# A graph transformer's node stages: typed products divided around two tiles' relation products, and output types loaded during transposes

### Which function is being tuned?

```python
def gt_layer(x, src, dst, ntype, etype, ...):
    k = typed_linear(x, ntype, Wk).reshape(n, H, HS)     # y = x @ W[type of the node]
    q = typed_linear(x, ntype, Wq).reshape(n, H, HS)
    v = typed_linear(x, ntype, Wv).reshape(n, H, HS)
    k_j, q_i, v_j = (k[src], q[dst], v[src])
    kw = rel_apply(k_j, etype, Watt)                     # per head and relation: 16x16 matrix
    a = (kw * q_i).sum(-1) * pri[:, etype].T / SQRT_D
    ...                                                  # softmax over the edges of each dst
    m = rel_apply(v_j, etype, Wmsg)
    agg = jax.ops.segment_sum(alpha[..., None] * m, dst, num_segments=n)
    out = jax.nn.silu(typed_linear(agg.reshape(n, HID), ntype, Wa))
    al = jax.nn.sigmoid(skip[ntype])[:, None]
    out = out * al + x * (1.0 - al)
    ...                                                  # layer norm, gain, shift
```

### What does the change do?

On TensorE `typed` becomes two functions. `keys_and_values` stays between the relation products of tiles 0 and 1 and gives the types' registers to `queries`, which stands between tiles 1 and 2, with a semaphore of its own. In the second node stage the aggregates' transposes move from ahead of the third relation product to ahead of the fourth, the output products from ahead of the fourth to behind it, and the types for the output products are loaded between the transposes of `flipped`. ScalarE's copies follow this order, and its gates move into the next iteration, behind the copy of the transposed embeddings. In the second node stage GpSimd stores a tile's queries ahead of its lines. Two semaphores of the preparation (`s_zeros` and `s_stats_ready`) become one that counts to two.

```diff
@@ -395,7 +394,8 @@
 
         s_et = sem("embedding_transposed")
         s_etc = sem("embedding_copied")
-        s_kv = sem("keys_values_queries_ready")
+        s_kv = sem("keys_values_ready")
+        s_q = sem("queries_ready")
         s_kvs = sem("keys_values_copied")
         s_kt = sem("keys_values_transposed")
         s_kvc = sem("transposed_keys_values_copied")
@@ -746,8 +746,8 @@
                     for t in range(ROWS_AHEAD):
                         last_row_gathered(t)
                     for t in range(TILES_N):
+                        query_stored(l, t)
                         line_stored(l, t)
-                        query_stored(l, t)
                         if t + ROWS_AHEAD < TILES_N:
                             last_row_gathered(t + ROWS_AHEAD)
                 for j in range(BT):
@@ -805,7 +805,7 @@
                     pe.wait_ge(s_etc, (l + 1) * NBATCH + embedded_before)
                 transposed(agg, s_at)
 
-            def outputs(l, b, typed_before=0):
+            def outputs(l, b, typed_before=0, types=None):
                 n = l * NBATCH + b
                 pe.wait_ge(s_atc, n + 1)
                 if n > 0:
@@ -813,8 +813,9 @@
                 if typed_before:
                     pe.wait_ge(s_qc, (l + 1) * NBATCH + typed_before)
                 for j in range(BT):
+                    w = types[j] if types else ds(type_of(b, j), 1)
                     mm = pe.matmul(bank(3, P, j * HID, (j + 1) * HID), agg_t[:, j * P:(j + 1) * P],
-                                   weights[:, ds(type_of(b, j), 1), 3, :].rearrange("p o d -> p (o d)"), start=True, stop=True)
+                                   weights[:, w, 3, :].rearrange("p o d -> p (o d)"), start=True, stop=True)
                 mm.then_inc(s_y, 1)
 
             def embedded(l, b):
@@ -828,28 +829,43 @@
                     pe.wait_ge(s_etc, n)
                 transposed(emb[:, b * BT:(b + 1) * BT, :], s_et)
 
-            def typed(l, b):
+            def typed_product(b, j, w, k):
+                return pe.matmul(bank(1 + k, P, j * P, (j + 1) * P), emb_t[:, j * P:(j + 1) * P], weights[:, w, k, :].rearrange("p o d -> p (o d)"),
+                                 start=True, stop=True)
+
+            def keys_and_values(l, b):
                 n = l * NBATCH + b
                 pe.wait_ge(s_etc, n + 1)
                 if n > 0:
                     pe.wait_ge(s_kvc, n)
+                types = []
+                for j in range(BT):
+                    types.append(ds(type_of(b, j), 1))
+                    for k in range(2):
+                        mm = typed_product(b, j, types[j], k)
+                mm.then_inc(s_kv, 1)
+                return types
+
+            def queries(l, b, types):
+                n = l * NBATCH + b
+                if n > 0:
                     pe.wait_ge(s_qc, n)
                 if l > 0:
                     pe.wait_ge(s_ye, min(b + 2, NBATCH))
                 for j in range(BT):
-                    part = slice(j * P, (j + 1) * P)
-                    w = ds(type_of(b, j), 1)
-                    for k in range(3):
-                        mm = pe.matmul(bank(1 + k, P, j * P, (j + 1) * P), emb_t[:, part], weights[:, w, k, :].rearrange("p o d -> p (o d)"),
-                                       start=True, stop=True)
-                mm.then_inc(s_kv, 1)
-
-            def flipped(l, b):
+                    mm = typed_product(b, j, types[j], 2)
+                mm.then_inc(s_q, 1)
+
+            def flipped(l, b, types_of=None):
                 pe.wait_ge(s_kvs, l * NBATCH + b + 1)
+                types = []
                 for k in range(2):
                     for j in range(BT):
                         mm = pe.transpose(bank(1 + k, P, j * P, (j + 1) * P), kv_s[:, k, j * P:(j + 1) * P], ident[:, :])
+                        if types_of is not None and j % 2:
+                            types.append(ds(type_of(types_of, len(types)), 1))
                 mm.then_inc(s_kt, 1)
+                return types
 
             def related(l, b, j):
                 n = l * NBATCH + b
@@ -871,7 +887,7 @@
                 pe.wait_ge(s_chunk, 1)
                 pe.wait_ge(s_slot, 1)
                 embedded(0, 0)
-                typed(0, 0)
+                queries(0, 0, keys_and_values(0, 0))
                 flipped(0, 0)
                 pe.wait_ge(s_codes, 1)
                 for b in range(NBATCH):
@@ -879,8 +895,10 @@
                         embedded(0, b + 1)
                     related(0, b, 0)
                     if b + 1 < NBATCH:
-                        typed(0, b + 1)
+                        types = keys_and_values(0, b + 1)
                     related(0, b, 1)
+                    if b + 1 < NBATCH:
+                        queries(0, b + 1, types)
                     related(0, b, 2)
                     if b + 1 < NBATCH:
                         flipped(0, b + 1)
@@ -896,7 +914,7 @@
                     aggregates(o, b)
                     outputs(o, b)
                 embedded(l, 0)
-                typed(l, 0)
+                queries(l, 0, keys_and_values(l, 0))
                 flipped(l, 0)
                 aggregates(o, 2, 1)
                 outputs(o, 2, 1)
@@ -905,16 +923,18 @@
                         embedded(l, b + 1)
                     related(l, b, 0)
                     if b + 1 < NBATCH:
-                        typed(l, b + 1)
+                        types = keys_and_values(l, b + 1)
                     related(l, b, 1)
+                    if b + 1 < NBATCH:
+                        queries(l, b + 1, types)
+                    related(l, b, 2)
+                    if b + 1 < NBATCH:
+                        out_types = flipped(l, b + 1, b + 3 if b + 3 < NBATCH else None)
                     if b + 3 < NBATCH:
                         aggregates(o, b + 3, b + 2)
-                    related(l, b, 2)
-                    if b + 1 < NBATCH:
-                        flipped(l, b + 1)
+                    related(l, b, 3)
                     if b + 3 < NBATCH:
-                        outputs(o, b + 3, b + 2)
-                    related(l, b, 3)
+                        outputs(o, b + 3, b + 2, out_types)
 
             def head_stage():
                 o = LAYERS - 1
@@ -1056,15 +1076,19 @@
                 n = l * NBATCH + b
                 act.wait_ge(s_et, n + 1)
                 if n > 0:
-                    act.wait_ge(s_kv, n)
+                    act.wait_ge(s_q, n)
                 act.activation(emb_t[:, :], ps[:, 0, 0:BN], copy).then_inc(s_etc, 1)
 
-            def typed(l, b):
+            def keys_and_values(l, b):
                 n = l * NBATCH + b
                 act.wait_ge(s_kv, n + 1)
                 if n > 0:
                     act.wait_ge(s_kt, n)
                 act.activation(kv_s[:, :, :], ps[:, 1:3, :], copy).then_inc(s_kvs, 1)
+
+            def queries(l, b):
+                n = l * NBATCH + b
+                act.wait_ge(s_q, n + 1)
                 if n == 0:
                     act.wait_ge(s_marks_out, 16)
                 act.activation(q_all[:, b * BT:(b + 1) * BT, :].rearrange("p t d -> p (t d)"), ps[:, 3, 0:BN], copy).then_inc(s_qc, 1)
@@ -1103,15 +1127,18 @@
 
             def first_nodes_stage():
                 embedded(0, 0)
-                typed(0, 0)
+                keys_and_values(0, 0)
+                queries(0, 0)
                 flipped(0, 0)
                 for b in range(NBATCH):
                     if b + 1 < NBATCH:
                         embedded(0, b + 1)
                     lines_copied(0, b, 0)
                     if b + 1 < NBATCH:
-                        typed(0, b + 1)
+                        keys_and_values(0, b + 1)
                     lines_copied(0, b, 1)
+                    if b + 1 < NBATCH:
+                        queries(0, b + 1)
                     lines_copied(0, b, 2)
                     if b + 1 < NBATCH:
                         flipped(0, b + 1)
@@ -1126,26 +1153,29 @@
                 gates(o, 1)
                 embedded(l, 0)
                 rooted(o, 1)
-                typed(l, 0)
+                keys_and_values(l, 0)
+                queries(l, 0)
                 flipped(l, 0)
                 aggregates(o, 2)
                 gates(o, 2)
                 for b in range(NBATCH):
                     if b + 1 < NBATCH:
                         embedded(l, b + 1)
+                    if 0 < b < NBATCH - 2:
+                        gates(o, b + 2)
                     lines_copied(l, b, 0)
                     if b + 1 < NBATCH:
-                        typed(l, b + 1)
+                        keys_and_values(l, b + 1)
                     lines_copied(l, b, 1)
                     if b + 2 < NBATCH:
                         rooted(o, b + 2)
-                    if b + 3 < NBATCH:
-                        aggregates(o, b + 3)
+                    if b + 1 < NBATCH:
+                        queries(l, b + 1)
```

(9 more changed lines are left out.)

### What did one profiled run look like?

How to read it: one execution, slowest core, us unless ns; L and a number is a source line. 1 busy time by engine, 2 the same in 40 slices (tenths; PEclk the granted TensorE clock), 3 DMA queues, 4 the chain that set the end, 5 groups by cost and what they waited for, 6 DMA issues and landing times.

```text
span 2575.0 us, 45080 instructions
## 1 busy us (share of the span) xinstructions
PE 1619.9 (63%) x9429; PEld 1386.4 (54%) x9429; DVE 1635.8 (64%) x4076; ACT 963.6 (37%) x1604; POOL 1794.8 (70%) x1865
## 2 busy tenths in 40 slices
PE   1553566766666666766577276776666666667654
PEld 0442556655655555656455265665565555556543
DVE  6334566767666666767445476676766666767645
ACT  0332333434343333334255243343333433434333
POOL 4645777777777777777444677777777777777654
PEclk9986676667677776667689577666666777766655
DMA  5855888888888888888255688888888888888640
GB/s 144 237 214 191 245 243 242 252 241 250 238 244 246 251 241 248 239 245 234 77 184 210 192 257 239 243 255 241 248 242 245 250 245 245 246 236 253 186 90 22
DMA packets 622798, 569.86 MB, mean 221 GB/s; under 512 B 92846, under 2 KB 548862, under 8 KB 616199
## 3 DMA queue, kind: packets, MB, share of 16 engines
q0 software_dynamic: 91520, 269.32, 35.0%
q1 hardware_dynamic: 274962, 165.48, 22.5%
q10 hardware_dynamic: 256064, 132.72, 17.8%
HBM read 390.90 MB, written 191.20 MB: 226 GB/s over the span
## 4 chain that ended last, share of the span: by engine, by line
POOL 49%; issue 21%; PE 14%; DMA 7%; DVE 5%; ACT 2%; SPq 2%; POOLq 1%; ACTq 0%; DVEq 0%
POOL big L730 46%; PE ps L1001 5%; DMA big<-line_table,slot_idx 4%; PE ps L865 2%; PE ps L843 2%; PE ps L816 1%; POOL x_slots L675 1%; DVE big L1458 1%; DVE big L1639 1%; PE ps L793 1%; DVE big L1685 1%; PE ps L955 1%; PE ps L851 0%; SPq L599 0%; POOL line_table L681 0%
## 5 line engine op out<-in xcount | busy, mean ns | idle before, releaser
L730 POOL DMA_INDIRECT big<-line_table,slot_idx x1568 | 1509.0, 962 | 495.9 <-issue 467.5
L1001 PE MATMUL ps<-big 128*128 128x136 f32 x3136 | 609.9, 379 | 307.6 <-DVE big L1685 260.5
L1001 PEld LDWEIGHTS ps<-big 128*128 128x128 f32 x3136 | 592.0, 283 | 331.7 <-issue 331.7
L955 PE MATMUL ps<-big,small 128*128 128x128 f32 x3136 | 571.6, 340 | 122.2 <-DMA big<-q_table 71.8
L955 PEld LDWEIGHTS ps<-big,small 128*128 128x128 f32 x3136 | 498.2, 242 | 144.0 <-issue 111.7
L1639 DVE TENSOR_TENSOR big<-big,ps 128x512 f32<-128x512 f32 x392 | 267.7, 683 | 446.8 <-DMA big<-line_table,slot_idx 408.5
L1229 ACT ACTIVATE small<-ps 128x408 f32<-128x408 f32 x588 | 264.7, 471 | 686.6 <-PE ps L1001 648.1
L1641 DVE TENSOR_REDUCE small<-big 128x32 f32<-128x512 f32 x392 | 269.0, 686 | 13.5
L1185 ACT ACTIVATE small<-small,part_minus 128x1024 f32<-128x1024 bf16 x196 | 223.7, 1141 | 112.9 <-ACT small L1215 62.8
L1630 DVE TENSOR_TENSOR big<-iota_row,cols 128x512 f32<-128x512 f32 x392 | 246.1, 690 | 0.1
L1685 DVE TENSOR_TENSOR big<-big,ps 128x512 f32<-128x512 f32 x392 | 242.2, 680 | 6.0 <-ACT small L1209 6.0
(11 more groups left out here) (223 smaller groups left out, 1586.5 us busy)
## 6 DMA issues: line engine op xcount, KB each, us to landing
big<-q_table SPq DMA_DIRECT2D x1274, 64.0 KB
row_table<-small ACTq DMA_DIRECT2D x196, 408.0 KB
small<-rel_rows SPq DMA_DIRECT2D x98, 512.0 KB
row_table<-small ACTq DMA_DIRECT2D x98, 272.0 KB
big<-line_table,slot_idx POOLq DMA_INDIRECT x1568
big<-q_table ACTq DMA_DIRECT2D x294, 64.0 KB
small<-reset_rows SPq DMA_DIRECT2D x196, 64.0 KB
small<-small SPq DMA_DIRECT2D x196, 8.5 KB
```

The costliest lines, as they stand in the source:

```text
L730: pool.indirect_dma_start(out=lines[:, e.b, t, :], out_offset=None, in_=line_table, in_offset=bass.IndirectOffsetOnAxis(ap=slot_idx[e.b][: ...
L955: mm = pe.matmul(bank(j % 2, P, t % QT * P, (t % QT + 1) * P), spread[:, t, :], window[e.u][:, t, :], start=True, stop=True)
L1001: mm = pe.matmul(bank(2 + (UNITS * e.r + unit) % BANKS, P, at, at + SUMS), hot[e.u][:, t, :], lines[:, e.b, t, AT_SUMS:LINE], start=True, ...
```

### How long did it take before?

| | before |
|---|---|
| median of 3 runs | 2575.22 us (2572.52 to 2575.48) |
| profiled execution: its own time | 2576.82 us |
| profiled execution: span | 2575.0 us |
| PE busy | 1619.9 us (63%) |
| PEld busy | 1386.4 us (54%) |
| DVE busy | 1635.8 us (64%) |
| ACT busy | 963.6 us (37%) |
| POOL busy | 1794.8 us (70%) |
| mean granted clock of TensorE | 0.713 of full speed |

### What did the forecast say?

The prediction placed the effect in the two node stages, where TensorE and the two copying engines take turns. Its terms, 17 + 5 = 22 us less 3 us for unseen waits, gave 2556 us, 8 times in 10 between 2547 and 2568.

### Faster or slower?

The kernel now needs 0.61% less time.

The changed kernel takes 2560.99 us (median of 5 runs, 2556.67 to 2562.72) against 2575.48 us for the kernel before in the same comparison (5 runs, 2572.52 to 2578.36): ratio 0.9939, 95% interval 0.9928 to 0.9951. The profiled execution took 2562.72 us, its span is 2560.9 us.

What follows compares the result with a forecast made beforehand.

Steps and rivals of the forecast that it cites:

- 17 us for the second node stage: Second node stage: 3.5 us for each of five iterations and about 2 us for two, 21 us, less 4 us.
- Aggregates out of the way: Second node stage: relation product ahead of the aggregates' transposes, which wait for VectorE, saves about 1.4 to 2 us per iteration.
- Output products: Second node stage: gaps of about 0.3 us before each type close with types loaded during transposes, some 1 us for four.
- Queries out from between the first and second relation product: Typed products: the queries' third, about 1.3 us, now runs while the second relation product's lines are copied.
- The two iterations without output products: Second node stage: the two iterations without output products save about 2 us.
- The 4 us taken off for type loads less hidden and for the gate ahead of a line copy: Second node stage: 4 us off for type loads less hidden in keys and values and the gate before ScalarE's line copy.
- First node stage: First node stage: only GpSimd's wait, 3.08 us per iteration, can be won; four iterations at 1.2 us give 5 us.
- The way to the other side, TensorE's lower clock in denser work: Denser work brings TensorE's lower clock, costing about 7 us an iteration, ending near 2595 us; held unlikely, slower 0.04.

### Why the prediction came out as it did

The main cause of the 14.5 us (2575.48 to 2560.99 us, ratio 0.9939, interval 0.9928 to 0.9951) is a shorter iteration of the second node stage, 14.92 instead of 17.95 us. TensorE no longer waits for VectorE's aggregates between the second and third relation product (these two now start 2.66 us apart instead of 4.56), and the output products no longer lie, with a type load before each, between the third and fourth (3.70 us instead of 4.70). That stage is 18.3 us shorter in the trace. The other 4 us went to the first node stage (+1.7) and to the edge stages, which the change doesn't touch (+0.9 and +1.5, no more than they differ between kernels here).

The new order on TensorE (aggregates' transposes ahead of the fourth relation product, output products behind it) doesn't bring this by itself. With it alone the kernel took 2586.6 us, ratio 1.0045; with the queries apart alone 2568.87 us, ratio 0.9974; with both and the store order but types loaded in the output products 2565.5 us, 0.9966; with everything but the queries apart 2574.42 us, 0.9995. Added up, the first two would leave a loss of 0.2%. Together they gain 0.34% (1.2 us of it by the store order, read from the traces and not run by itself), because queries and output products share a PSUM bank. Kept with the queries, keys and values wait until ScalarE's gate, the activation that reads the output products, has emptied it (2.90 us without work on TensorE before them), and apart they don't (0.54 us). The Trainium skill, in Perfetto Trace Analysis, Optimizing Tensor Performance, says that independent groups of matmuls should rotate through different PSUM banks, so that one group's eviction overlaps the next one's matmuls. By that rule the keys and values, in banks of their own, should pass the gate, and the two traces agree (0.54 against 2.90 us idle).

Point by point:

- The time: 2556 us was forecast, between 2547 and 2568, and 2560.99 was measured. Direction and range held, but in part by luck: the forecast of 17 us for the second node stage stands beside 18.3, and 2.9 of these came from the stage's start and end, which the sum left out, while three of its terms failed (the queries' 1.3 us an iteration, 2 us for two iterations, 5 us for the first node stage).
- Aggregates out of the way, forecast 1.4 to 2 us an iteration: right, 1.9 us. That VectorE's aggregates, and not the line copy, ended that wait was read rightly from the timeline.
- Output products, forecast about 1 us for four closed gaps: the size of the iteration's gain was right, 1.0 us, but the way was only partly seen. The loads moved into the transposes cost 1.05 us there; without the early loads the iteration is 2.6 us longer, as the output products now stand ahead of the next embeddings.
- Queries out from between the first and second relation product, forecast 1.3 us by a third of the matmuls' time: this step failed. That span went from 6.04 to 5.91 us. Two things ate the gain. A third of the matmuls isn't a third of the time where each tile's type must be loaded first: keys and values of a tile took 0.71 us and started 0.9 to 1.5 us apart, and from their first start to the second relation product it is still 4.23 us, where it was 4.97 with the queries, so 0.7 us was saved. And they start 1.68 us into the span instead of 1.08, since in the new order the output products push the embeddings and their copy back; that took 0.6 us. With the types of keys, values and queries fixed to a constant the span fell to 3.53 us, and the kernel to 2539.58 us, ratio 0.9832, so the loads of the types are what fills it. What the queries' move is worth lies elsewhere: without it the span is 9.05 us.
- The two iterations without output products, forecast some 2 us together: this step failed as well, they took 29.6 us instead of 29.4. In the first of them a relation product fell to the lower clock (2.09 us instead of 1.15), and the transposes of the embeddings waited 1.07 us for VectorE.
- The stage's start and end, put at nothing: 1.7 and 1.2 us. At the start, the transposes of the first keys and values no longer wait for their copy (1.11 us before), because it now runs beside the queries' matmuls. At the end, no queries are stored any more behind the last lines, as a tile's queries now go ahead of its lines (from the last store of lines to the first gather of the edge stage 5.36 us instead of 6.58).
- The 4 us taken off for type loads less hidden and for the gate ahead of a line copy: the first was the right worry. The gate's place cost nothing that shows, as the second relation product waits for keys and values; only with the types fixed did it wait for that copy, 0.40 us.
- First node stage, forecast 5 us: this step failed too. It lost 1.7 us in the profiled execution. The three kernels with queries beside keys and values began the first edge stage at 229.22, 229.99 and 229.18, the three with queries apart and types loaded at 230.95, 229.80 and 228.19: no gain shows. An iteration there got 0.6 us shorter where TensorE kept its higher clock (13.82 against 14.43 us), half of the 1.2 forecast, but in each of these three one or two relation products between 170 and 205 us took 1.67 to 2.09 us instead of 1.15, and in none of the three with queries beside keys and values did one there. That GpSimd's stores were near, so that only its wait of 3.08 us an iteration could be won, was read rightly: with the types fixed TensorE's iteration fell to 11.00 us, GpSimd's stores ran without a wait, 12.0 us for a batch, and the stage ended at 221.15, 8.1 us earlier than before the change.
- The way to the other side, TensorE's lower clock in denser work: it didn't come in the second node stage, where the mean granted clock from 1303 to 1396 was 0.93 before and 0.96 after, and 0.76 with the new order alone, whose iterations are the longest (20.42 us). Over 72 to 226 us, the first node stage, it was 0.88 before and 0.83 after. Whether parting the queries from keys and values brings that, or it differs by chance, stays open.

### What carries over to other kernels?

A new order on an in-order engine is judged by what each piece waits for, the bank it writes included: here two moves that alone gained 0.26% and lost 0.45% gained 0.34% together (with the order of the stores, worth 1.2 us of it), and laying the loads of indices into another gap brought that to 0.61%. Before a product group is priced by its matmul time, look at the spacing of its starts: if it is set by index loads, moving matmuls out shortens little (0.7 of the 1.3 us forecast here), while one run with fixed indices shows what the loads hold back (23 to 28 us here, more than the change gained). And a sum that comes out near the measured time is checked stage by stage and term by term: here terms that failed and gains that were left out made up for each other.

### What did the runs show of the hardware?

- Loading an index into a register of TensorE paced short matmul groups. Output products with one load each started 0.7 to 0.8 us apart in the kernel before, for 0.48 us of matmul; with the indices loaded earlier four of them took 1.16 us. Keys and values started 0.9 to 1.5 us apart for 0.71 us; with constant indices four tiles took 2.05 us. Using a register that is already loaded in a weight address cost nothing that shows: the eight matmuls of the queries took 1.16 us with registers and 1.16 us with constant indices.
- A load behind a wait isn't hidden by the wait: after the copy of the embeddings had ended (1345.24), the first typed product began at 1346.27, 1.03 us later; with constant indices it began 0.42 us after the copy (1342.79 to 1343.21), when the relation product ahead of it was done.
- Laid between transposes, the four loads are not free either: the span that holds the transposes was 3.70 us with them and 2.65 us without.
- Indirect stores on GpSimd, issued one behind the other, started 1.29 us apart (51 in a row from 151.57 to 216.28 us with the types fixed).
